# A recommender tower on one core: attention output stored as two parts, a per-tile order in the interaction stage, coefficients one chunk ahead in the last stage

**Profile.** How to read it: one execution, slowest core, us unless ns; L and a number is a source line. 1 busy time by engine, 2 the same in 40 slices (tenths; PEclk the granted TensorE clock), 3 DMA queues, 4 the chain that set the end, 5 groups by cost and what they waited for, 6 DMA issues and landing times. The chain is left out here.

```text
span 3471.4 us, 38444 instructions
## 1 busy us (share of the span) xinstructions
PE 3013.6 (87%) x13344; PEld 2458.6 (71%) x13344; DVE 1560.3 (45%) x1754; ACT 1059.6 (31%) x1335; POOL 886.0 (26%) x360
## 2 busy tenths in 40 slices
PE   8999999999999999979999999967777877047787
PEld 7887787778887887868888888856565656034555
DVE  2145255121156245115555555545666565386531
ACT  2123334122124224123333333334343333012222
POOL 4444444444444444425000000011112121000000
PEclk9999999999999999989999999988898889578888
DMA  4322345452232344452212122232232322632200
GB/s 146 97 97 91 104 145 160 158 150 91 96 96 91 121 145 123 145 193 86 64 57 72 50 71 73 73 109 82 91 130 87 108 85 73 263 132 105 103 25 1
DMA packets 194243, 363.33 MB, mean 105 GB/s; under 512 B 14065, under 2 KB 118513, under 8 KB 184434
## 3 DMA queue, kind: packets, MB, share of 16 engines
q1 hardware_dynamic: 193138, 362.18, 31.6%
q0 software_dynamic: 1024, 0.07, 0.1%
HBM read 267.82 MB, written 94.38 MB: 104 GB/s over the span
## 5 line engine op out<-in xcount | busy, mean ns | idle before, releaser
L205 POOL TENSOR_TENSOR w_lo<-raw,w_hi 128x1024 fp32r<-128x1024 f32 x272 | 675.8, 2485 | 851.1 <-ACT w_hi L221 851.1
L415 PE MATMUL acc<-act_hi,w_hi 128*128 128x512 f32 x1664 | 653.0, 392 | 30.9 <-DVE act_lo L377 14.1
L416 PE MATMUL acc<-act_lo,w_hi 128*128 128x512 f32 x1664 | 649.7, 390 | 0.0
L417 PE MATMUL acc<-act_hi,w_lo 128*128 128x512 f32 x1664 | 649.6, 390 | 0.0
L221 ACT ACTIVATE w_hi<-raw 128x1024 fp32r<-128x1024 f32 x272 | 287.9, 1059 | 949.6 <-PE acc L417 936.8
L415 PEld LDWEIGHTS acc<-act_hi,w_hi 128*128 128x128 f32 x1664 | 313.9, 189 | 101.9 <-issue 17.2
L416 PEld LDWEIGHTS acc<-act_lo,w_hi 128*128 128x128 f32 x1664 | 314.0, 189 | 66.0 <-issue 1.0
L417 PEld LDWEIGHTS acc<-act_hi,w_lo 128*128 128x128 f32 x1664 | 313.8, 189 | 65.5
L1288 PE MATMUL wops<-o_hi,wo_hi 128*128 128x512 f32 x256 | 118.6, 463 | 166.0 <-issue 86.1
L842 PE MATMUL proj<-s_hi,wt_hi 128*128 128x512 f32 x512 | 207.9, 406 | 20.3 <-DMA s_lo<-s_scratch 15.8
L620 POOL TENSOR_TENSOR pt<-w_t,mask 128x2048 f32<-128x2048 f32 x16 | 58.4, 3650 | 615.8 <-DVE w_t L800 615.8
(11 more groups left out here) (199 smaller groups left out, 5245.2 us busy)
## 6 DMA issues: line engine op xcount, KB each, us to landing
raw<-in_enc_w SPq DMA_DIRECT2D x272, 512.0 KB, 3.5
s_scratch<-stage SPq DMA_DIRECT2D x128, 256.0 KB, 4.4
s_hi<-s_scratch SPq DMA_DIRECT2D x16, 1024.0 KB, 4.8
s_lo<-s_scratch SPq DMA_DIRECT2D x16, 1024.0 KB, 6.8
o_scratch<-o_out SPq DMA_DIRECT2D x64, 256.0 KB, 3.7
z_scratch<-z_out SPq DMA_DIRECT2D x32, 512.0 KB, 3.1
u_scratch<-u_out SPq DMA_DIRECT2D x32, 512.0 KB, 4.0
unit<-u_scratch SPq DMA_DIRECT2D x8, 2048.0 KB, 12.7
```

The costliest lines, as they stand in the source:

```text
L205: pool.tensor_tensor(dst, raw[:, u, :], hi.bitcast(F32), ALU.subtract).then_inc(lo_done, 1)
L415: pe.matmul(acc[u][:, :], wh, hi[:, kk, :], start=kk == 0, stop=False)
L416: pe.matmul(acc[u][:, :], wh, lo[:, kk, :], start=False, stop=False)
L417: last = pe.matmul(acc[u][:, :], wl, hi[:, kk, :], start=False, stop=kk == KT - 1)
```

**Old kernel.**

| | before |
|---|---|
| median of 3 runs | 3474.27 us (3473.92 to 3477.12) |
| profiled execution, its own time | 3473.19 us |
| its span | 3471.4 us |
| TensorE (PE) busy | 3013.6 us, 87% |
| VectorE (DVE) busy | 1560.3 us, 45% |
| ScalarE (ACT) busy | 1059.6 us, 31% |
| GpSimd (POOL) busy | 886.0 us, 26% |
| DMA traffic | 363 MB moved by DMA, mean 105 GB/s |

**Task.**

```python
sr = enc(er_W1, ..., er_W2, er_b2)          # x @ W1.T, layernorm, gelu, @ W2.T -> [B, N, D]
si = enc(ei_W1, ..., ei_W2, ei_b2)          # B=1024, N=4, D=512, H=8
qr, kr, vr = heads(sr @ Wq_r.T + bq_r), ... # the same with si for qi, ki, vi
ar, ai = q . conj(k)
w = softmax(sqrt(ar**2 + ai**2 + 1e-8) * HD**-0.5)
out_r, out_i = w @ vr, w @ vi
attn_r = out_r @ Wo_r.T + bo_r
attn_i = out_i @ Wo_i.T + bo_i
R = einsum('bnd,ned->bne', attn_r, int_Wr) - einsum('bnd,ned->bne', attn_i, int_Wi)
I = einsum('bnd,ned->bne', attn_r, int_Wi) + einsum('bnd,ned->bne', attn_i, int_Wr)
phase = arctan2(Ii * Rj - Ri * Ij, Ri * Rj + Ii * Ij)
f = cos(phase) * strength[..., None]        # strength: embeddings looked up by ids
sup_r, sup_i = einsum('bijd,bjd->bd', f, R), einsum('bijd,bjd->bd', f, I)   # then scaled to norm 1
mr = sup_r @ meas_Mr.T - sup_i @ meas_Mi.T
mi = sup_r @ meas_Mi.T + sup_i @ meas_Mr.T
z = gelu(layernorm(sqrt(mr**2 + mi**2) @ post_W.T + post_b))
h = relu(concatenate([z, r_x], 1) @ W_top1 + b_top1)
y = relu(h @ W_top2 + b_top2) @ W_top3
```

**Patch.**

- Attention: ScalarE writes o rounded (the high part), VectorE subtracts it from the same PSUM sums into `o_low`, and both are stored, in a layout by token and feature tile, by 16 stores a half chunk in place of 4. TensorE's `attend` waits for the low part's subtraction in place of the copy.
- Interaction: o's two parts are loaded straight into the matmul operands. Each tile has a fixed slot: ScalarE copies, squares and takes roots of one tile before the next one; VectorE finishes the unit vector of the tile before, then forms z and the squared length of this one. A unit's last tile is finished among the projections of the next unit. z has three buffers, u one; squares get their own tile, and z, f and u are stored separately as each gets ready. GpSimd keeps only the low parts of two maps per token.
- Last stage: `cosines` is cut in `products` and `flags`; products, flags, sums and the first coefficients are made one chunk earlier in the order of the engines, layernorm statistics follow one step earlier, and the waits for weights stand where each weight is first used.

The core of the diff (semaphore declarations, and the removed versions of functions shown in the kernel above, are left out):

```diff
-                sp.wait_ge(o_set, 8 * c + 4 * hh + 4 + CREDIT)
-                for r in range(2):
-                    for par in range(2):
-                        sp.dma_start(o_dram[r, hh, bass.ds(c, 1), par * HD:(par + 1) * HD].rearrange("c p d t -> p (c d) t"),
-                                     o_out[r * HD:(r + 1) * HD, hh].rearrange("p (d a) t -> p a d t", a=2)[:, par]
-                                     ).then_inc(o_stored[hh], 16)
+                for x, src, ready in ((0, o_out, o_set), (1, o_low, o_low_set)):
+                    sp.wait_ge(ready, 8 * c + 4 * hh + 4 + CREDIT)
+                    for r in range(2):
+                        for par in range(2):
+                            for d in range(2):
+                                sp.dma_start(o_dram[r, x, :, par * HD:(par + 1) * HD, 2 * hh + d, bass.ds(c, 1), :]
+                                             .rearrange("n p c b -> p n (c b)"),
+                                             src[r * HD:(r + 1) * HD, hh, 2 * d + par].rearrange("p (n b) -> p n b", b=P)
+                                             ).then_inc(o_stored[hh], 16)
...
+            def take_o_low(c, hh, g):
+                dve.wait_ge(o_set, 8 * c + 4 * hh + g + 1 + CREDIT)
+                dve.tensor_tensor(o_low[:, hh, :, g:T:G].bitcast(F32R), avp[g % 2][:, :].rearrange("p (h t) -> p h t", h=HH),
+                                  o_out[:, hh, :, g:T:G], ALU.subtract).then_inc(o_low_set, 1)
...
                     take_scores(c, 1, i)
+                    if i % 2 == 0:
+                        take_o_low(c, 0, i // 2)
...
+                for g in range(G):
+                    take_o_low(c, 1, g)
...
-                pe.wait_ge(o_set, n - 1 + CREDIT)
+                pe.wait_ge(o_low_set, n - 1 + CREDIT)
...
         a_lo = sb("a_lo", [P, 3, DT, HB], F32R)
-        a_raw = sb("a_raw", [P, 3, HB])
-        z_out = sb("z_out", [P, 2, 2, D])
-        u_out = sb("u_out", [P, 2, 2, D])
+        a_raw = sb("a_raw", [P, 2, 2, HB])
+        a_sum = sb("a_sum", [P, HB])
+        z_out = sb("z_out", [P, ZB, 2, D])
+        u_out = sb("u_out", [P, 2, D])
         f_out = sb("f_out", [P, 2, D])
+        sq = sb("sq", [P, 2, D])
         root = sb("root", [P, D])
...
+            def load_o(k, r):
+                n, h = k // HALVES, k % HALVES
+                for x, t in ((0, o_hi), (1, o_lo)):
+                    sp.dma_start(t[:, r].bitcast(F32),
+                                 o_dram[r, x, n, :, :, h * BT:(h + 1) * BT, :].rearrange("p f c b -> p f (c b)")
+                                 ).then_inc(o_in[r], 16)
...
+            def store_z(t):
+                c, n = place(t)
+                sp.wait_ge(z_set, 2 * t + 2)
+                sp.dma_start(z_dram[c, :, :, n, :], z_out[:, t % ZB, :, :]).then_inc(z_stored[t % ZB], 16)
+
+            def store_f(t):
+                c, n = place(t)
+                sp.wait_ge(root_set, 2 * t + 2)
+                sp.dma_start(f_dram[c, :, n, :], f_out[:, t % 2, :]).then_inc(f_stored[t % 2], 16)
+
+            def store_u(t):
+                c, n = place(t)
                 sp.wait_ge(unit_set, t + 1)
-                sp.dma_start(z_dram[c, :, :, n, :], z_out[:, b, :, :]).then_inc(out_stored[b], 16)
...
+                    for r in range(2):
+                        sp.wait_ge(wo_done, 2 * DT * (k + 1) - 1 + r)
+                        load_o(k + 1, r)
+                for m in range(BT):
+                    t = BT * k + m
+                    if t:
+                        store_u(t - 1)
+                    store_z(t)
+                    store_f(t)
+                    if m == 0 and h == 0 and n + 1 < N:
                         sp.wait_ge(m_lo_pool, 2 * n + 2)
-                        sp.wait_ge(m_lo_dve, 2 * n + 2)
                         for r in range(2):
...
-                pool.wait_ge(o_hi_done, 2 * k + r + 1)
-                pool.tensor_tensor(o_lo[:, r].rearrange("p a b -> p (a b)"), o_raw[:, :, :].rearrange("p a b -> p (a b)"),
-                                   o_hi[:, r].rearrange("p a b -> p (a b)").bitcast(F32), ALU.subtract).then_inc(o_lo_done, 1)
-
-            for k, n, h in units:
-                if h == 0:
-                    low_m(n)
-                if k + 1 < UNITS:
-                    for r in range(2):
-                        low_o(k + 1, r)
...
+            def raw_a(k, j, r):
+                wait(act, a_lo_done, 3 * (DT * k + j - 1))
+                act.wait_ge(wo_done, 2 * DT * k + 2 * j + r + 1)
+                act.activation(a_raw[:, j % 2, r, :], wops[r][:, :], ACT.Identity,
+                               bias=wo_b[:, r, j:j + 1]).then_inc(a_raw_set, 1)
+                act.wait_ge(a_raw_set, 2 * DT * k + 2 * j + r + 1)
+                act.activation(a_hi[:, 2 - r, j, :], a_raw[:, j % 2, r, :], ACT.Copy).then_inc(a_hi_done, 1)
...
-                act.activation(z_out[:, b, 0, :], kps[b][0][:, :], ACT.Copy).then_inc(k1_out, 1)
+                wait(act, unit_set, t - ZB + 1)
+                wait(act, z_stored[t % ZB], 16 * (t // ZB))
+                act.activation(z_out[:, t % ZB, 0, :], kps[t % 2][0][:, :], ACT.Copy).then_inc(k1_out, 1)
...
+                if k:
+                    first_term(t - 1)
                 if h == 0:
                     high_m(n, 0)
+                for j in range(DT):
+                    raw_a(k, j, 0)
+                    if j == 0 and k:
+                        squares(t - 1)
+                    raw_a(k, j, 1)
+                    high_sum(k, j)
+                    if h == 0 and j < 2:
+                        high_m(n, j + 1)
+                    if j == 2 and k:
+                        roots(t - 1)
+                for m in range(BT - 1):
+                    first_term(t + m)
+                    squares(t + m)
+                    roots(t + m)
+            first_term(TILES - 1)
+            squares(TILES - 1)
+            roots(TILES - 1)
...
+            def to_unit(t):
+                dve.wait_ge(root_set, 2 * t + 1)
+                dve.reciprocal(root[:, :], root[:, :]).then_inc(root_inverse, 1)
+                dve.wait_ge(root_inverse, t + 1)
+                wait(dve, u_stored, 16 * t)
+                dve.tensor_tensor(u_out[:, :, :], z_out[:, t % ZB], root[:, :].unsqueeze(1).broadcast_to([P, 2, D]),
+                                  ALU.mult).then_inc(unit_set, 1)
...
+                    keep_z(t - 1)
+                for j in range(DT):
+                    low_a(k, j, 0, 2, a_raw[:, j % 2, 0, :])
+                    if j == 0 and k:
+                        power(t - 1)
+                    sum_a(k, j)
+                    low_a(k, j, 1, 1, a_raw[:, j % 2, 1, :])
+                    low_a(k, j, 2, 0, a_sum[:, :])
+                    if h == 0 and j == 2:
+                        low_m(n)
+                    if h == 1 and n + 1 < N and j == 1:
+                        subtract_maps(n + 1)
+                    if h == 1 and n + 1 < N and j == 2:
+                        add_maps(n + 1)
+                for m in range(BT):
+                    if t + m:
+                        to_unit(t + m - 1)
+                    if m < BT - 1:
+                        keep_z(t + m)
+                        power(t + m)
+            keep_z(TILES - 1)
+            power(TILES - 1)
+            to_unit(TILES - 1)
...
+                for m in range(BT):
+                    wait(pe, z_set, 2 * (BT * k + m) - 2)
+                    if m == 0:
+                        pe.wait_ge(a_lo_done, 3 * DT * (k + 1) - 3)
+                        for x in range(3):
+                            if h == 0 and x < 2:
+                                pe.wait_ge(m_lo_pool, 2 * n + x + 1)
+                            elif h == 0:
+                                pe.wait_ge(m_lo_dve, n + 1)
+                            product(m, x, range(DT - 1))
+                        pe.wait_ge(a_lo_done, 3 * DT * (k + 1))
+                        for x in range(3):
+                            last = product(m, x, (DT - 1,))
+                    else:
+                        for x in range(3):
+                            last = product(m, x, range(DT))
                     last.then_inc(k_done, 1)
...
-            act.wait_ge(post_in, 48)
-            act.wait_ge(top_in, TOP_IN)
+            first_coefficients(0)
+            first_coefficients(1)
             for c in range(CH + 2):
-                if c < CH:
-                    first_coefficients(c)
-                if 2 <= c:
-                    variance_root(c - 2)
                 if 1 <= c <= CH:
+                    measured_squares(c - 1)
                     amp_root(c - 1)
-                if c < CH:
-                    keep_turned(c)
-                if 1 <= c <= CH:
                     keep_amp(c - 1)
                 if 2 <= c:
                     gelu(c - 2)
+                if c < CH:
+                    keep_turned(c)
+                if 2 <= c:
                     relu1(c - 2)
```

(194 more changed lines are left out.)

96 lines of the change are left out of this document (14 added, 82 removed).

**Forecast.** The prediction took the release of z to hold the interaction stage, with TensorE's own work left after the change. Its terms, 3474 - 185 - 35 - 60 + 25, gave 3219 us; it forecast 3215 us, range 3150 to 3285.

**Effect.** The edit saved 7.7% of the run time.

The changed kernel takes 3207.84 us (median of 4 runs, 3207.45 to 3209.79) against 3474.1 us (the kernel before, median of 4): ratio 0.9234, 95% interval 0.9218 to 0.9249. Its profiled span is 3206.1 us, 265.3 less than before.

The account below looks back on a forecast made before the run.

Parts of the forecast that it names:

- What holds the interaction stage is the release of z, and a third buffer and separate stores cure it: Interaction stage: ScalarE's 208.0 us of waits for f's store hold TensorE; separate stores and a third z buffer leave TensorE's work.
- Taking the split of o out of the stage is part of its gain: Interaction stage: loading and splitting of o leave the units; no size of its own, within the stage's 185 us.
- 185 us from the interaction stage: Interaction stage: from 640.10 to 455 us, being 433 us of TensorE work at clock 0.97 plus some waits.
- 35 us from the last stage's start: Last stage's start: of 82.6 us to the first transposes, VectorE waits 42.6 for a load needed later; about 35 go.
- 60 us from the seven chunk steps: Last stage's seven chunk steps: 71.8 us of TensorE waits for weighted z; made a chunk ahead, about 60 go.
- 25 us given back in attention: Attention: 64 subtractions and four times as many stores join; charged 25 us, with little shown to size it.
- Slower if VectorE's work follows the products instead of running beside them: Interaction stage: fixed slots make VectorE's work follow each tile's products; stage 861 us, kernel 3625 us; slower given 0.03.

**Why the prediction was right on the time and half wrong on the cause.**

**The main cause.** The change brought 266 us, from 3474.1 to 3207.84. The largest part, 174.0 us, is the interaction stage, where ScalarE had waited 208.0 us for a tile's stores before it could reuse the tile's z buffer and now doesn't wait for them at all. Two such waits stood in each of the 8 units, one behind the other: the second tile's root and u came behind the third tile's copy and z in the engines' fixed order, and the third tile's copy itself waited for the first tile's stores. The order of one slot a tile removes that. With the changed kernel put back to two z buffers and grouped stores it took 3212.52 us, only 4.7 more, and the wait was 11.7 us. In the kernel before, putting the second tile's u first, two lines moved, took it from 3474.5 to 3403.86 us. The order is not the only way: once o's split was moved to attention, the stage with its tail took 600.1 us (659.9 before), 503.1 with z's early release alone, 486.1 with the slots alone and 480.0 with both. Of the 174.0 us, 135.5 are gaps between TensorE's matmuls (157.5 to 22.0 us) and 38.5 its busy time, which fell as the granted clock rose.

**Step by step.**

- *What holds the interaction stage is the release of z, and a third buffer and separate stores cure it.* Half right. The wait was real, and it was what held the stage. But the third buffer and the separate stores are not what the changed kernel owes its gain to: in its order they are worth 4.7 us, hardly more than the noise. They are a cure in the old order: with o's split moved to attention, adding them took the kernel from 3447.89 to 3349.15 us. Either the order or the release suffices for most of it; the wait's name (a store) pointed to the store, while the second of each unit's two delays came from what stood ahead of that store in the engines' order.
- *Taking the split of o out of the stage is part of its gain.* Right, with a size that the prediction did not give: alone it took 59.8 us from the stage, gave back 35 in attention and up to the first projection, and left 24 us (3447.89 us). Most of it can be had from GpSimd: with only its subtraction shortened, 1920 of its 2048 columns left out, the stage lost 53.2 us, and VectorE's 32 multiplications into u took 51.3 us in place of 94.0. In the timeline of the kernel before, such a multiplication takes 4.15 and 5.20 us beside a GpSimd subtraction, where the shortest takes 1.22, and both times it ends 1.08 us after the subtraction. The Trainium skill's page "SBUF — State Buffer", section "Who interferes with whom", says that a VectorE instruction with two SBUF inputs contends with a GpSimd instruction that reads SBUF and that the shared port pair is an exclusive lock; the trace agrees, 4.15 and 5.20 against 1.22 us.
- *185 us from the interaction stage: TensorE's busy time scaled with the granted clock, 433 us, and 22 us of waits.* It was 174.0 us. TensorE's busy time fell from 482.56 to 444.11 us as the granted clock went from 0.87 to 0.98, not to the 433 us of the estimate: scaling all of the busy time by the clock took off too much here. The waits came out as put, 22.0 us in all (466.10 - 444.11).
- *35 us from the last stage's start.* The stretch from the last product to the first transpose lost 46.4 us. The prediction counted 82.6 us from the first load to the first transposes; the first load is issued 3.6 us later than it took it to be, and the stretch was 79.0 us, which became 38.5. Putting the early waits for weights back on all three engines cost 29.2 us and made the start 26.0 us longer; about 14.5 us more go beside having one chunk's cosines ahead of the first sums in place of two, which the prediction left out and no run shows alone.
- *60 us from the seven chunk steps.* It was 73.6 us, and 7.2 more after them. The waits went as said: TensorE's idle time fell from 88.0 to 26.3 us. The term left out the clock: TensorE's busy time fell from 243.87 to 231.96 us at a granted clock of 0.94 in place of 0.85. No run took the order a chunk ahead away by itself, but the gain is the last stage's own: in the kernel with o's split moved and z released early, where the last stage was the old one, the seven steps still took 331 us.
- *25 us given back in attention.* 33.0 us, and 2.9 more to the first projection. The 64 subtractions take 1.08 us each, and TensorE's waits for VectorE grew with them: for the score sums' VectorE step from 3.0 to 21.4 us, and to 10.2 us for `o_low` where it had waited 2.3 us for ScalarE's copy. These are 26.3 of the 33.0 us by the trace, and 5.4 more are busy time; no run took the subtractions alone away. The waits, two lines of the kernel before and two of the changed one (total us, times, longest):

```profile
PE scp L890 <- DVE sc L770: 3.0, 16, 0.2
PE avp L911 <- ACT o_out L695: 2.3, 8, 0.3
...
PE scp L905 <- DVE sc L776: 21.4, 24, 1.2
PE avp L926 <- DVE o_low L781: 10.2, 8, 1.4
```

- *Slower if VectorE's work follows the products instead of running beside them.* It did not follow them: VectorE was busy 340.57 us within the 466.10 us in which TensorE was busy 444.11.

That the sum, 3219, and the forecast of 3215 us (4 below its own sum, for no reason given) came so near is luck in part, since the terms' errors cancel: 11 us too much for the interaction and 11 too little for attention and the step behind it on the one side, 32 us too little for the last stage on the other.

**Left open.** The slots were not run with o's split still in the stage. What deferring a unit's last tile into the next projections is worth, apart from the order of the other tiles, was not separated.

**What to carry to other kernels.**

When a wait for a store holds a buffer, follow the chain behind that store before adding buffers: look for work on the stored tile that stands behind the waiting instruction in some engine's own order, since two waits that chain in this way cost twice. Several cures for one wait don't add up; here z's early release was worth 98.7 us in the old order and 4.7 us in the new one, so credit a part only by a run that takes it away. And stage-wide waits belong where the data is first used: 29.2 us here.

**What the runs showed of the hardware.**

VectorE's multiplication into u took longer beside another engine's work: least 1224 ns, median 2251 ns and most 5275 ns in the kernel before, median 1225 ns once GpSimd's subtraction of o was short, and at most 1229 ns in the changed kernel, where it is gone. And TensorE's busy time for the same 1920 matmuls was 482.56 us at a mean granted clock of 0.87, with 157.5 us of gaps between them, 454.95 us at 0.97, with 31.9 (o's split moved and z released early), and 444.11 us at 0.98, with 22.0: with the gaps closed the same work was 38 us shorter besides.
